# Third layer's attention: two of the next group's six weight roundings moved ahead of the copy of the probabilities in ScalarE's last turn of a group

### What is the reference?

```python
qkv = jnp.einsum('bsh,oh->bso', hidden_states, Wqkv)   # 32 query heads, 8 key and 8 value heads of 128
...
xq = _apply_rope(xq, cos, sin)
xk = _apply_rope(xk, cos, sin)
...
scores = jnp.einsum('bqhd,bkhd->bhqk', xq, xk) * scale
scores = jnp.where(causal[None, None, :, :], scores, jnp.float32(-1e+30))
probs = jax.nn.softmax(scores, axis=-1)
out = jnp.einsum('bhqk,bkhd->bqhd', probs, xv).reshape(b, s, N_HEADS * HEAD_DIM)
attn_output = jnp.einsum('bsd,hd->bsh', out, Wo)
```

### Which lines change?

In ScalarE's last turn of each group that has a successor, units 0 and 1 of the next group are rounded ahead of the two copies of the probabilities to `PH`, behind the copy of the values to `vT2`. Units 2 to 5 stay where all six were. All other instructions of all engines are the same, in the same order.

```diff
-            def l2_slot(g, j, step, one, two, next_heads=None, more_heads=None):
+            def l2_slot(g, j, step, one, two, first_heads=None, next_heads=None, more_heads=None):
...
                     copy(vT2[:, :], PS[:, 2, SEQ:2 * SEQ], e2["vt"])
+                if first_heads is not None:
+                    first_heads()
                 if one:
                     for tb, n in ((0, slice(0, 1)), (1, slice(1, 3))):
...
             def l2_group(g, first, more):
+                def first_heads():
+                    l2_heads(g + 1, range(2))
+
                 def next_heads():
-                    l2_heads(g + 1, range(6))
+                    l2_heads(g + 1, range(2, 6))
...
-                    l2_slot(g, j, True, not first or j >= 1, not first or j >= 2, next_heads if j == NB - 1 and more else None,
-                            {1: wo_heads, 2: sum_head}.get(j))
+                    l2_slot(g, j, True, not first or j >= 1, not first or j >= 2, first_heads if j == NB - 1 and more else None,
+                            next_heads if j == NB - 1 and more else None, {1: wo_heads, 2: sum_head}.get(j))
```

### What does the profiler show before the change?

How to read it: one execution, slowest core, us unless ns; L and a number is a source line. 1 busy time by engine, 2 the same in 40 slices (tenths; PEclk the granted TensorE clock), 3 DMA queues, 4 the chain that set the end, 5 groups by cost and what they waited for, 6 DMA issues and landing times.

```text
span 1525.5 us, 26083 instructions
## 1 busy us (share of the span) xinstructions
PE 1391.6 (91%) x9252; PEld 1202.8 (79%) x9252; DVE 1046.1 (69%) x2049; ACT 735.5 (48%) x1996; POOL 433.2 (28%) x328
## 2 busy tenths in 40 slices
PE   3889999899999696989999999999999999948998
PEld 2777777667777584879898999899998999837887
DVE  6688778959999644456676666676666766763554
ACT  3777777622222222336556565556555665522332
POOL 5100000122222641324343442414343443224000
PEclk9999999989999897799999999999999999979999
DMA  6101020212230001111212120010212120010000
GB/s 207 29 2 29 1 71 2 84 63 102 105 117 0 21 0 35 45 35 28 70 29 69 28 69 27 21 48 28 69 28 69 28 69 28 0 63 7 15 14 28
DMA packets 39687, 67.92 MB, mean 45 GB/s; under 512 B 4940, under 2 KB 13799, under 8 KB 39618
## 3 DMA queue, kind: packets, MB, share of 16 engines
q1 hardware_dynamic: 37522, 65.69, 13.7%
q10 hardware_dynamic: 2096, 1.33, 0.3%
HBM read 60.68 MB, written 2.13 MB: 41 GB/s over the span
## 4 chain that ended last, share of the span: by engine, by line
PE 71%; issue 9%; DVE 8%; ACT 6%; POOL 4%; DMA 1%; SPq 0%; POOLq 0%; DVEq 0%; ACTq 0%
PE PS L347 18%; PE PS L349 17%; PE PS L348 17%; PE PS L1833 2%; PE PS L1482 2%; PE PS L1820 2%; PE PS L1819 2%; PE PS L1818 2%; POOL E_sw L546 1%; DVE ln_xn L937 1%; ACT A_p L694 1%; POOL A_sw L479 1%; PE PS L1522 1%; ACT A_pT L598 1%; PE PS L1426 1%
## 5 line engine op out<-in xcount | busy, mean ns | idle before, releaser
L347 PE MATMUL PS<-XNH,E_WL 128*128 128x256 f32 x768 | 215.8, 281 | 6.6 <-POOL E_WL L462 5.8
L349 PE MATMUL PS<-XNH,E_WH 128*128 128x256 f32 x768 | 214.8, 280 | 0.0
L348 PE MATMUL PS<-XNL,E_WH 128*128 128x256 f32 x768 | 214.3, 279 | 0.0
L546 POOL TENSOR_TENSOR E_sw<-E_sw,rope2s 128x1024 f32<-128x1024 f32 x64 | 105.0, 1641 | 267.6 <-ACT E_sw L598 267.6
L1259 DVE TENSOR_REDUCE E_nb<-PS 128x4 f32<-128x512 f32 x64 | 61.3, 958 | 163.4 <-PE PS L1820 163.4
L347 PEld LDWEIGHTS PS<-XNH,E_WL 128*128 128x128 f32 x768 | 144.5, 188 | 11.0 <-POOL E_WL L462 8.8
L348 PEld LDWEIGHTS PS<-XNL,E_WH 128*128 128x128 f32 x768 | 144.5, 188 | 1.0
L349 PEld LDWEIGHTS PS<-XNH,E_WH 128*128 128x128 f32 x768 | 144.2, 188 | 0.0
L462 POOL TENSOR_TENSOR E_WL<-raw,E_WH 128x512 fp32r<-128x512 f32 x80 | 102.7, 1313 | 131.9 <-ACT E_WH L598 131.9
L598 ACT ACTIVATE E_sw<-PS 64x256 f32<-64x256 f32 (+1 forms) x128 | 89.4, 699 | 104.6 <-PE PS L349 103.1
L808 ACT ACTIVATE E_p<-PS,E_nb 128x128 f32<-128x128 f32 (+1 forms) x256 | 104.2, 420 | 35.4 <-DVE E_nb L1259 35.4
(11 more groups left out here) (269 smaller groups left out, 4113.3 us busy)
## 6 DMA issues: line engine op xcount, KB each, us to landing
raw<-in_w SPq DMA_DIRECT2D x104, 256.0 KB, 2.9
words<-in_words SPq DMA_DIRECT2D x11, 768.0 KB, 4.2
wo<-in_wo SPq DMA_DIRECT2D x32, 256.0 KB, 3.9
zb<-z_scratch SPq DMA_DIRECT2D x11, 384.0 KB, 4.8
scb<-in_scales SPq DMA_DIRECT2D x11, 384.0 KB, 5.6
X<-in_x SPq DMA_DIRECT2D x8, 256.0 KB, 5.6
SGH<-XNH SPq DMA_DIRECT2D x8, 256.0 KB, 2.7
SGL<-XNL SPq DMA_DIRECT2D x8, 256.0 KB, 2.8
```

Source lines behind the costliest of these rows:

```text
L347: nc.tensor.matmul(o, sl, mh, start=first, stop=False, **shared)
L348: nc.tensor.matmul(o, sh, ml, start=False, stop=False, **shared)
L349: return nc.tensor.matmul(o, sh, mh, start=False, stop=last, **shared)
L546: nc.gpsimd.tensor_tensor(E_sw[:, heads, :], E_sw[:, heads, :], rope2s[:, :].unsqueeze(1).broadcast_to([P, heads.stop - heads.start, SEQ]) ...
```

### What were the times without the change?

| what | value |
|---|---|
| time, median of 3 (lowest, highest) | 1525.61 us (1525.4, 1527.39) |
| profiled execution, its own time | 1527.51 us |
| span of the profile | 1525.5 us |
| TensorE matmuls busy | 1391.6 us, 91% |
| VectorE busy | 1046.1 us, 69% |
| ScalarE busy | 735.5 us, 48% |
| GpSimd busy | 433.2 us, 28% |
| share of TensorE in the chain that ended last | 71% |
| TensorE's waits at L347 for GpSimd's `E_WL` (L462) | 5.8 us, 7 times, longest 0.8 us |
| granted TensorE clock, 660 to 1315 us | 1.00 |

### Did it help?

The edit hardly moved the run time (-0.44%).

The changed kernel took 1519.57 us (median of 6 runs, 1518.11 to 1522.54) against 1526.51 us before (6 runs, 1525.4 to 1527.82). The ratio is 0.9956, with a 95% interval from 0.9945 to 0.9967, so it is faster by 6.9 us, and the interval holds 5.0 to 8.4 us.

The account below looks back on a forecast made before the run. TensorE was taken to bound the stage, nearly gapless from 660 to 1315 us; 7 borders by 1.05 us save 7.3 us, so 1525.6 less 7.3 gives 1518.3 us, between 1516.6 and 1521.8.

Parts of the forecast that it names:

- The cause: At seven group borders TensorE waits for the next group's first rest, late because ScalarE rounds at 984.13; the wait disappears whole.
- The size at a border: First projection could start near 985.44, starts at 986.43: 0.99 us lost plus first matmul's filling, 1.05 us per border.
- The pause: Two roundings of 0.54 us each fit ScalarE's 1.55 us idle time before the probabilities' copy, some 0.4 us to spare.
- the way to the other side: Roundings overrun ScalarE's pause (unit not landed, or GpSimd slowing VectorE), costing some 1 us net seven times: near 1532; slower 0.03.
- The step that was off: GpSimd needs 1.3 us per rest, has units 0 and 1 near 980.0 and 981.3; moved work delays nothing behind it.
- Units 2 and 3: Their rests keep old times, 986.1 and 987.4 at the latest; TensorE asks for them at 988.3 and 989.7.
- The later waits: Later waits of the border turn have slack, as ScalarE and VectorE finish their tail earlier; no new wait appears.

### Why was the prediction right?

The prediction said 1518.3 us, in a range from 1516.6 to 1521.8, and 7.3 us saved; 1519.57 us and 6.9 us were measured. In the profiles, the stretch of the third layer's attention that holds all seven borders between groups became 7.67 us shorter. Of the 1.3 us between 1518.3 and 1519.57, 0.9 us is the kernel before, which took 1526.51 us in these runs and not 1525.61. The mechanism was right; three of its steps, told below, were off or not reckoned, and cost nothing.

**The cause.** TensorE had finished a group and waited 0.83 us, at each of seven borders, for the rest of the next group's first weight unit. GpSimd was idle then, and late because ScalarE rounded that unit as one of its last works in the turn. The main cause of the gain is that this first rest now starts some 6 us earlier (0.98 us behind the start of ScalarE's copy to `vT`, where it was 7.07 us). With the early roundings kept, but GpSimd's rests held back to their old start, the kernel took 1526.41 us, ratio 0.9994 to the kernel before, and TensorE waited 5.9 us in seven waits for `E_WL` again. With one unit rounded early instead of two it took 1519.08 us, so the first rest carries all of the gain. Where the roundings stand matters little as long as this rest is in time: with both behind the copies to `PH` the kernel took 1520.06 us.

**The size at a border.** Predicted was 1.05 us: 0.99 of missing start and a little for the first matmul behind the pause. Measured were 1.09 to 1.10 us (groups of 83.64 instead of 84.73 us). The profile's idle time of 0.83 us understates it. A gap is better read from start to start, here 1.22 us against 0.23 between neighbours, which is 0.99; and the first matmul behind it lasted 0.39 instead of 0.28 us, which is the other 0.11.

**The pause.** Predicted was that two roundings fit into ScalarE's 1.55 us of waiting for the transposes with 0.4 us to spare. They left 0.50 us. The Trainium skill says in "PSUM — Partial Sum Buffer", section "Engine vs sequencer instructions", that ScalarE, VectorE and GpSimd work through their queues strictly first in, first out. The trace agrees in the experiment with all six units rounded ahead of the copies to `PH`, where a copy whose input was ready stood behind a unit for whose data ScalarE idled 2.07 us. That kernel took 1537.77 us. It shows the way to the other side that the prediction named: moved work that outruns the pause holds up the probabilities.

**The step that was off.** The prediction had GpSimd at 1.3 us per rest, with units 0 and 1 done near 980.0 and 981.3, and nothing behind the moved work delayed. The first rest did take 1.28 us alone, but the two together took 3.52 us, 0.9 us more than reckoned, and VectorE's addition to `E_T` (the rotated queries and keys) took 2.03 instead of 1.21 us. Both run at the same time now and keep each other off. The sizes fit an exclusive turn: rest 0 runs from 972.95 to about 974.2, the addition then ends at 975.31 (1.1 us later), and rest 1 ends at 976.47 (1.2 us later again). The Trainium skill has this as a rule in "SBUF — State Buffer", section "Who interferes with whom": a VectorE instruction with two inputs in SBUF contends with a GpSimd instruction that reads SBUF, and one with at most one such input, outside its two-port modes, doesn't. The trace agrees: with two units rounded behind the `PH` copies, `E_T` (two SBUF inputs) was back at 1.21 us and `QKL`, the rest of the rotated queries and keys (two SBUF inputs), went from 1.55 to 3.77 us, while `PL` (one input in PSUM) kept its 1.22 us for the larger part. The row to foresee it stood in the trace before the change: in each group's third turn, where GpSimd sums the output weights, the same addition took 1.97 us.

```profile
958.16 1.97 DVE L1285 TENSOR_TENSOR E_T<-E_T,E_sw 128x1024 f32<-128x1024 f32 x1
```

The late first rest of the kernel before had met VectorE too. It took 1.56 us at each border, and the other five 1.28 to 1.31, while `QKL` was being made until 985.24; the 1.3 us of the prediction is a mean that hides this. By the difference, some 0.3 us of TensorE's old wait came from it, an estimate, as no run has the one without the other. The prediction had named GpSimd's earlier work slowing VectorE as a way to a loss, but had not reckoned it. The meeting came, and that it cost nothing is luck: VectorE had 0.61 us of idle time ahead of its second part of `PL`. The second rest had room enough, as it ended 3.2 us ahead of the border.

**Units 2 and 3.** The prediction said that they keep their old times, near 986.1 and 987.4. These are the times at which it had units 0 and 1 done before; units 2 and 3 were done near 988.9 and 990.1. The figures are right for another reason: the later rests move up two places in GpSimd's list. Units 2 and 3 were done 0.98 and 2.2 us behind the border's first projection (near 980.6 and 981.9, against 979.64), and TensorE asks for them 2.8 and 4.2 us behind it.

**The later waits.** Predicted was that they have slack, as the tails are done earlier. In the kernel before there was next to none. The last result of the turn is `OL`, the rest of the attention's output, and TensorE's step behind the projections waits for it. VectorE and TensorE in the kernel before:

```profile
990.72 1.29 DVE L1329 TENSOR_TENSOR OL<-PS,OH 128x512 fp32r<-128x512 f32 x2
```

```profile
992.15 0.61 PE L1810 MATMUL PS<-mask_ts,identb 128*128 128x256 bf16 x4
```

`OL` was ready at 992.01, 0.14 us ahead of that step. Had the projections alone moved forward by 1.1 us, TensorE would have waited about 1.0 us for it: an estimate from these rows, and nearly the whole gain. It did not, because the first rest does two things. It ends TensorE's wait, and it frees the buffer of the sixth unit early, so that ScalarE's wait of 2.47 us for this unit is gone. In the changed kernel `OL` was ready at 982.60 and the step began at 985.25, so the slack grew from 0.14 to 2.65 us. No run has the first rest early and the sixth unit late, so the two are not shown apart.

**From 7.67 to 6.9 us.** The medians of whole runs move by more than the difference between the two numbers: the six runs of the changed kernel lie 4.4 us apart. Ahead of the place where the change acts, six profiles were up to 3.5 us apart. The two numbers agree within that, and no mechanism is needed for the rest.

### What carries over to other kernels?

Where the bounding engine waits for a chain of helpers (round, subtract, project), look at when the helper's first item starts, and not at how many items there are: one item brought forward by 6 us ended the wait, and the second earned no time. Fill an in-order engine's pause only with work whose inputs are surely there and which is shorter than the pause; an item that needs a buffer freed by the very chain it starts turned a gain of 7 us into a loss of 10 us, by the medians. Look also at the next wait in the list: here it had only 0.14 us of slack, and by the estimate above it would have taken back nearly all of the gain if the same first item had not freed a buffer early. Before GpSimd's work is moved, see which VectorE instructions it will meet: in these kernels those with two inputs in SBUF waited for it, or made it wait (1.21 to 2.03 us, and 1.28 to 2.29 us).

### What did the runs show of the hardware that had not been expected?

TensorE's clock can fall behind quite short pauses. In the kernel with all six units rounded ahead of the copies to `PH`, TensorE paused 1.12 us and then 0.42 us more at the first border, and from about 733 the granted clock was at the lower of its two levels, 1.2 GHz, for some 3 us. Its timeline:

```profile
731.41 0.47 PE L347 MATMUL PS<-PH,VL 128*128 128x512 f32 x1 [1.12 <-DVE PL L1317]
...
732.76 0.58 PE L347 MATMUL PS<-PH,VL 128*128 128x512 f32 x1 [0.42 <-DVE PL L1317]
```

Stretches of this kernel, with the busy time of each engine, the granted clock, the DMA share and GB/s; the first three lie at that border, the last at the next one:

```profile
731.00:733.00 2.00, 1.17 (x4) 0.72 (x5) 1.78 (x3) 1.40 (x2) 2.00 (x3) 1.00 0.73 186
...
734.00:735.00 1.00, 1.00 (x4) 0.81 (x3) 1.00 (x2) 0.42 (x1) 0.00 (x0) 0.50 0.97 250
735.00:736.00 1.00, 1.00 (x6) 0.90 (x5) 1.00 (x3) 0.42 (x2) 0.00 (x0) 0.50 1.03 338
...
818.00:820.00 2.00, 0.94 (x3) 0.48 (x3) 1.78 (x3) 1.74 (x2) 2.00 (x3) 1.00 0.75 224
```

A matmul of 512 columns at that border, in the timeline, against 0.39 us otherwise:

```profile
734.00 0.63 PE L347 MATMUL PS<-PH,VL 128*128 128x512 f32 x1
```

It didn't happen at every border, though the pauses are alike. The clock fell at the first, fourth and seventh, behind first pauses of 1.12, 1.26 and 1.38 us, and stayed at 1.00 at the other four, behind 1.24 to 1.36 us, so the length of the pause alone doesn't decide it; what does is not shown. The group behind the first border took 87.31 us and the next 85.79 us, so one fall costs 1.5 us. Three falls and 2.2 us at seven borders (4.5 and 15.4 us) account for 19.9 of the 20.05 us by which the stretch with all borders is longer in this kernel's profile than in the changed one's. In the kernel before, and in the one with the rests held back, a pause of 0.83 or 0.84 us at each of the seven borders left the clock at 1.00.
